# Seven products for the second pair's down projections, with operands kept in DRAM

### What is the reference?

```python
def _L0_attn_ref(x, ...):
    q = k = x @ Wqk + bqk
    v, u = silu(x @ Wv + bv), silu(x @ Wu + bu)
    q = k = elu(_heads(q))                      # 16 heads of 32
    kv = einsum('bhnd,bhne->bhde', k, _heads(v))
    out = layernorm(einsum('bhnd,bhde->bhne', q, kv) joined, ln_g, ln_b)
    return (u * out) @ Wo + bo

def _L0_ffn_ref(x, w_gate, w_up, w_down):
    gated = silu(x @ w_gate.T) * (x @ w_up.T)   # 2048 hidden
    return gated @ w_down.T

xn = layernorm(x)                               # x: 1 x 2048 x 512, fp32
x + _L0_attn_ref(xn, ...) * silu(_L0_ffn_ref(xn, ...))
```

### Which lines change?

In the first pair the split operands of every weight group, of `w_down` and of four sums of its blocks are stored to DRAM; in the second pair they are loaded from there and neither GpSimd nor ScalarE makes them again. In the second pair the down projections of steps 0 to 6 use seven products for each half of the output columns, over four sums of h's blocks (the first, T1, on VectorE, the other three on GpSimd), and their second half runs inside the up group, after its third product. `f` then holds sums in another basis, which four subtractions (`f_finish`) turn back before the last step, which stays plain. The loads of the second half of the down operands are in two parts, each with a wait of its own, and `u` is loaded a step later than before. To make room, `p1` and `bv_all` lose their tiles: the snapshot of the first product goes to `u2`. Cut to its core:

```diff
+        PART_OPS = ((A11, 2, 0), (S1, 2, 2), (S3, 2, 4), (A22, 1, 6))
+
+        def part_of(tensor, gamma, n):
+
+            op, ops, _ = PART_OPS[n]
+            return wop(tensor, gamma, op, ops)
+
+        def part_in_dram(j, lo, n):
+
+            _, ops, at = PART_OPS[n]
+            return ops_dram[j][lo][:, at * OP:(at + ops) * OP]
+
...
+        def by_seven(C):
+
+            return NCP <= C < 2 * NCP - 1
+
+        def sevens(C):
+
+            return min(max(C - NCP, 0), NCP - 1)
+
+        def sums(C, n):
+
+            return 8 * C + 6 * sevens(C) + n
+
...
+        H_SUMS = (T3, T1, T2, T4)
 
...
+            def store_ops(gamma):
+
+                for n in range(4):
+                    sp.wait_ge(w_split, splits(ring(gamma), n + 1))
+                    for lo, tensor in enumerate((wop_hi, wop_lo)):
+                        sp.dma_start(part_in_dram(gamma, lo, n), f32(part_of(tensor, gamma, n)))\
+                          .then_inc(ops_stored[gamma % 2], 16)
+
+            def load_ops(gamma, which=(1, 0, 3, 2)):
+
                 if gamma > LAST:
                     return
+                j = gamma % NG
+                for n in which:
+                    if j == K0 + 1 or j == K0 and n == 3:
+                        sp.wait_ge(v_ready, 2 * NB * 2)
+                    else:
+                        sp.wait_ge(prod_done, prods(gamma - (1 if j == K0 else 2), (5, 4, 7, 6)[n]))
+                    if j <= K0 + 1:
+                        sp.wait_ge(ops_stored[(NG - 1 - j) % 2], 16 * 8 * (NG // 2))
+                    for lo, tensor in enumerate((wop_hi, wop_lo)):
+                        sp.dma_start(f32(part_of(tensor, gamma, n)), part_in_dram(j, lo, n))\
+                          .then_inc(ops_loaded[j % 2][n], 16)
+
...
+            def store_wd(c):
+                sp.wait_ge(d_split, 2 * (c + 1))
+                for lo in range(2):
+                    if c == NCP - 1:
+                        sp.dma_start(wd_dram[lo], f32(wd[:, 2 * lo * TILE:2 * (lo + 1) * TILE])).then_inc(wd_stored, 16)
+                        continue
+                    sp.dma_start(seven_dram[c][:, lo, A11, :], f32(wd_plain(lo, 0)[:, 0:OP])).then_inc(wd_stored, 16)
+                    sp.dma_start(seven_dram[c][:, lo, A12:A22 + 1, :].rearrange("p a n -> p (a n)"),
+                                 f32(wd_plain(lo, 1))).then_inc(wd_stored, 16)
+
+            def store_ds(c):
+                sp.wait_ge(ds_split, 2 * (c + 1))
+                for lo, tensors in enumerate((xb_hi, xb_lo)):
+                    sp.dma_start(seven_dram[c][:, lo, S1:S4 + 1, :].rearrange("p a n -> p (a n)"), f32(ds_stage(tensors)))\
+                      .then_inc(ds_stored, 16)
+
+            def load_sevens(c, g_, first, last, loaded):
+
+                columns = slice(g_ * P, (g_ + 1) * P)
+                if first == A11 and last == S4:
+                    sp.dma_start(f32(wd[:, 0:2 * N_PROD * P]).rearrange("p (a n) -> p a n", n=P),
+                                 seven_dram[c].rearrange("p l a n -> p (l a) n")[:, :, columns]).then_inc(loaded, 16)
+                    return
+                for lo in range(2):
+                    sp.dma_start(f32(wd_sevens()[:, lo, first:last + 1, :]), seven_dram[c][:, lo, first:last + 1, columns])\
+                      .then_inc(loaded, 16)
+
+            def load_wd(c):
+
+                sp.wait_ge(f_ready, sums(NCP + c, 0))
+                if c == NCP - 1:
+                    for lo in range(2):
+                        sp.dma_start(f32(wd[:, 2 * lo * TILE:2 * (lo + 1) * TILE]), wd_dram[lo]).then_inc(wd_loaded, 16)
+                    return
+                if c == 0:
+                    sp.wait_ge(wd_stored, 64 * (NCP - 1) + 32)
+                    sp.wait_ge(ds_stored, 32 * (NCP - 1))
+                load_sevens(c, 0, A11, S4, wd_loaded)
+
+            def load_wd_second(c):
+
+                sp.wait_ge(f_ready, sums(NCP + c, 4))
+                load_sevens(c, 1, A11, A11, wd_loaded)
+                load_sevens(c, 1, S1, S3, wd_loaded)
+                sp.wait_ge(f_ready, sums(NCP + c, N_PROD))
+                load_sevens(c, 1, A12, A22, wd_rest_loaded)
+                load_sevens(c, 1, S4, S4, wd_rest_loaded)
+
...
+            def next_weights(gamma):
+
+                if gamma < NG:
+                    load_raw(gamma)
+                    store_ops(gamma - 2)
+                else:
+                    load_ops(gamma)
+
...
                 for c in range(NCP):
                     if c < NCP - 1:
-                        load_raw(gate(p, c + 1))
-                        load_raw(up(p, c + 1))
+                        next_weights(gate(p, c + 1))
+                    if p == 0 and c < NCP - 1:
+                        next_weights(up(p, c + 1))
+                        store_wd(c)
+                        store_ds(c)
+                        load_down(c + 1)
                     elif p == 0:
+                        store_ops(gate(0, c))
+                        store_ops(up(0, c))
                         load_wv_again()
-                        load_raw(group(1, K0))
-                        load_raw(group(1, K0 + 1))
-                    load_down(NCP * p + c + 1)
+                        load_ops(group(1, K0), (1, 0))
+                        sp.wait_ge(c22_done, up(0, c) + 1)
+                        load_bv(1)
+                        load_ops(group(1, K0), (3, 2))
+                        load_ops(group(1, K0 + 1))
+                        store_wd(c)
+                        load_wd(0)
+                    elif c >= 1:
+                        load_wd_second(c - 1)
+                        load_wd(c)
...
+                    s = c // 2
                     if p == 1 and c % 2 == 0 and 2 <= c <= 6:
 
-                        s = c // 2
                         sp.wait_ge(o_ready, NB * s)
                         sp.dma_start(half_of(ra, 0), q_dram[s]).then_inc(q_loaded, 16)
+                    if p == 1 and c % 2 == 1 and c >= 3:
+
+                        sp.wait_ge(y_stored, 16 * s)
+                        sp.dma_start(half_of(ra, 1), u_dram[s]).then_inc(u_loaded, 16)
+                    if p == 1 and c < NCP - 1:
+                        load_ops(up(p, c + 1))
+                    if p == 1 and c % 2 == 0 and 2 <= c <= 6:
+
                         sp.wait_ge(y_done, NK * s)
                         sp.dma_start(y_dram[s - 1], half_of(ra, 1)).then_inc(y_stored, 16)
-                        sp.wait_ge(y_stored, 16 * s)
-                        sp.dma_start(half_of(ra, 1), u_dram[s]).then_inc(u_loaded, 16)
-
-            sp.wait_ge(w_split, splits(ring(LAST), 4))
-            sp.dma_start(raw[:, :, :], w_o).then_inc(wo_loaded, 16)
+
...
+            def down_sums(c):
+
+                a11, a21 = raw_down[:, 0, 0:OP], raw_down[:, 0, OP:2 * OP]
+                a12, a22 = raw_down[:, 1, 0:OP], raw_down[:, 1, OP:2 * OP]
+                pool.wait_ge(d_loaded, 16 * (c + 1))
+                pool.wait_ge(w_split, splits(ring(gate(0, c + 1)), 3))
+                pool.tensor_tensor(wsum[:, 0, :], a21, a22, ALU.add).then_inc(ds_sum, 1)
+                pool.tensor_tensor(wsum[:, 2, :], a11, a21, ALU.subtract).then_inc(ds_sum, 1)
+                pool.wait_ge(ds_sum, 4 * c + 1)
+                pool.tensor_tensor(wsum[:, 1, :], wsum[:, 0, :], a11, ALU.subtract).then_inc(ds_sum, 1)
+                pool.wait_ge(ds_sum, 4 * c + 3)
+                pool.tensor_tensor(wsum[:, 3, :], wsum[:, 1, :], a12, ALU.subtract).then_inc(ds_sum, 1)
+
+            def down_sum_los(c):
+                for n in range(2):
+                    pool.wait_ge(ds_hi, 2 * c + n + 1)
+                    half_ = slice(n * TILE, (n + 1) * TILE)
+                    pool.tensor_tensor(ds_stage(xb_lo)[:, half_], wsum[:, 2 * n:2 * n + 2, :].rearrange("p a n -> p (a n)"),
+                                       f32(ds_stage(xb_hi)[:, half_]), ALU.subtract).then_inc(ds_split, 1)
+
+            def h_sums(C):
+
+                c = C - NCP
+                b12, b21, b22 = (hb[:, i, :] for i in (BLOCK_12, BLOCK_21, BLOCK_22))
+                pool.wait_ge(h_done, 3 * C + 3)
+                pool.wait_ge(ht_sum_dve, c + 1)
+                pool.tensor_tensor(h_sum(T3), b22, b12, ALU.subtract).then_inc(ht_sum, 1)
+                pool.wait_ge(h_split, h_parts(C, 1))
+                pool.wait_ge(ht_sum, 3 * c + 1)
+                pool.tensor_tensor(h_sum(T2), b22, h_sum(T1), ALU.subtract).then_inc(ht_sum, 1)
+                h_sum_los(C, range(0, 3))
+                pool.wait_ge(h_split, h_parts(C, 3))
+                pool.wait_ge(ht_sum, 3 * c + 2)
+                pool.tensor_tensor(h_sum(T4), h_sum(T2), b21, ALU.subtract).then_inc(ht_sum, 1)
+                h_sum_los(C, range(3, 4))
+
...
-                    act.wait_ge(u2_done, gamma)
-                act.activation(p1[:, :], bank[BA][:, :], ACT.Copy).then_inc(p1_done, 1)
+                    act.wait_ge(c12_done, gamma)
```

(153 more changed lines are left out.)

247 lines of the change are left out of this document (145 added, 102 removed).

### What did one profiled run look like?

How to read it: one execution, slowest core, us unless ns; L and a number is a source line. 1 busy time by engine, 2 the same in 40 slices (tenths; PEclk the granted TensorE clock), 3 DMA queues, 4 the chain that set the end, 5 groups by cost and what they waited for, 6 DMA issues and landing times.

```text
span 702.8 us, 10153 instructions
## 1 busy us (share of the span) xinstructions
PE 692.2 (98%) x3698; PEld 576.0 (82%) x3698; DVE 447.6 (64%) x685; ACT 312.6 (44%) x554; POOL 395.8 (56%) x399
## 2 busy tenths in 40 slices
PE   8999999999999999999999999999999999999997
PEld 7877888888888888887888888888888888888786
DVE  6696365646756574769564465856577566758864
ACT  3577844325254334525487642434243423523330
POOL 4688676575463765344648676555663636423341
PEclk9999999999999999999999999999999999999999
DMA  7114420511101021202046442107113410523682
GB/s 231 54 60 165 167 90 31 180 63 57 61 31 60 31 68 37 76 5 86 31 151 240 151 151 76 34 23 259 61 31 90 180 61 31 158 111 129 242 297 112
DMA packets 21761, 73.29 MB, mean 104 GB/s; under 512 B 2768, under 2 KB 2768, under 8 KB 18768
## 3 DMA queue, kind: packets, MB, share of 16 engines
q1 hardware_dynamic: 21712, 72.63, 29.6%
HBM read 54.80 MB, written 17.83 MB: 103 GB/s over the span
## 4 chain that ended last, share of the span: by engine, by line
PE 92%; DVE 5%; issue 1%; ACT 1%; DMA 1%; POOL 0%; SPq 0%; DVEq 0%; ACTq 0%
PE bank L1263 29%; PE bank L1265 29%; PE bank L1264 29%; PE bank L1427 2%; PE bank L1378 1%; PE bank L1282 1%; PE bank L1436 1%; PE bank L1389 1%; DVE hb L1090 1%; DVE xb_lo L1172 1%; DMA f<-in_x 1%; DVE g L1182 0%; DVE rb L1052 0%; DVE rb L937 0%; DVE f L1149 0%
## 5 line engine op out<-in xcount | busy, mean ns | idle before, releaser
L467 POOL TENSOR_TENSOR wop_lo<-raw,wop_hi 128x512 fp32r<-128x512 f32 x80 | 83.5, 1044 | 135.4 <-ACT wop_hi L580 133.9
L1263 PE MATMUL bank<-xt_hi,wop_hi 128*128 128x512 f32 x352 | 137.2, 390 | 2.0 <-DVE xt_lo L957 1.3
L1265 PE MATMUL bank<-xt_hi,wop_lo 128*128 128x512 f32 x352 | 137.0, 389 | 0.0
L1264 PE MATMUL bank<-xt_lo,wop_hi 128*128 128x512 f32 x352 | 137.0, 389 | 0.0
L1149 DVE TENSOR_TENSOR f<-f,bank 128x512 f32<-128x512 f32 x112 | 76.8, 687 | 69.5 <-PE bank L1265 69.4
L1263 PE MATMUL bank<-xb_hi,wop_hi 128*128 128x512 f32 x272 | 107.3, 394 | 0.5 <-DVE xb_lo L1172 0.5
L1264 PE MATMUL bank<-xb_lo,wop_hi 128*128 128x512 f32 x272 | 105.9, 389 | 0.0
L1265 PE MATMUL bank<-xb_hi,wop_lo 128*128 128x512 f32 x272 | 105.9, 389 | 0.0
L467 POOL TENSOR_TENSOR wop_lo<-wsum,wop_hi 128x512 fp32r<-128x512 f32 x80 | 102.7, 1306 | 0.0
L1265 PE MATMUL bank<-h_hi,wd_lo 128*128 128x512 f32 x256 | 99.6, 389 | 0.0
L1263 PE MATMUL bank<-h_hi,wd_hi 128*128 128x512 f32 x256 | 99.6, 389 | 0.0
(11 more groups left out here) (122 smaller groups left out, 1152.3 us busy)
## 6 DMA issues: line engine op xcount, KB each, us to landing
raw<-in_w_in SPq DMA_DIRECT2D x40, 512.0 KB, 4.0
raw_down<-in_w_down SPq DMA_DIRECT2D x16, 512.0 KB, 3.4
q_dram<-rb SPq DMA_DIRECT2D x4, 1024.0 KB, 4.9
ra<-q_dram SPq DMA_DIRECT2D x4, 1024.0 KB, 7.2
ra<-u_dram SPq DMA_DIRECT2D x4, 1024.0 KB, 4.9
y_dram<-ra SPq DMA_DIRECT2D x3, 1024.0 KB, 9.2
f<-in_x SPq DMA_DIRECT2D x8, 256.0 KB, 6.9
raw<-in_w_v SPq DMA_DIRECT2D x4, 512.0 KB, 5.2
```

The costliest lines, as they stand in the source:

```text
L467: pool.tensor_tensor(wop(wop_lo, gamma, op, ops), src, f32(wop(wop_hi, gamma, op, ops)), ALU.subtract)\
L1263: pe.matmul(out, w[0], a[0], start=first, stop=False, skip_group_check=onto)
L1264: pe.matmul(out, w[0], a[1], start=False, stop=False, skip_group_check=onto)
L1265: return pe.matmul(out, w[1], a[0], start=False, stop=last, skip_group_check=onto)
```

### How fast was the old version?

| what | value |
|---|---|
| time, median of 3 | 703.77 us (703.7 to 705.08) |
| profiled execution, its own time | 704.58 us |
| its span | 702.8 us |
| TensorE busy | 692.2 us (98%) |
| VectorE busy | 447.6 us (64%) |
| ScalarE busy | 312.6 us (44%) |
| GpSimd busy | 395.8 us (56%) |
| DMA | 73.29 MB, mean 104 GB/s |
| chain that ended last | PE 92%, DVE 5% |

### What did the forecast say?

TensorE was taken to bound the kernel, busy for all of 60 us in both loops. From 703.8 us, 9.5 us of removed matmuls came off and 2.5 us of waits and final subtractions were added: 696.8 us, range 693.8 to 704.

### What happened to the run time?

The kernel now needs 4.8% more time.

The change made the kernel slower: 738.17 us median of four executions (736.28 to 739.76) against 704.01 us before, a ratio of 1.0484 with a 95% interval of 1.0467 to 1.0501. The profiled execution has a span of 734.9 us against 702.8.

A forecast was written before the change was run, and what follows sets the result against it.

The forecast's parts named there:

- in the first pair six operations a step of at most 1.3 us on 17 of 30 us, which fits: GpSimd's added work in the first pair's steps: claimed to fit beside its busy time of 17 of 30 us.
- The waits for stores: First pair's start, where slots wait for their stores, second half's operands, and change of pairs: 2 us of new TensorE waits.
- The DMA traffic: About 7 MB a step in either pair, at 0.349 MB per us: 20 us of each 29, fits on average.
- The gain of 9.5 us: Seven of sixteen down projection products change: 42 TensorE matmuls removed at 0.227 us each, all on the path.
- VectorE: Fourteen additions into f instead of eight: 4.1 us more a step, about 23 of 29 busy, bursts absorbed.
- The end: The four last subtractions on f at the end: no more than 0.5 us.
- The strongest way to slower: Small pieces make loads late: TensorE waits some 2 us in seven steps, as much in first-pair stores; about 709 us; slower 0.21.

### Why was the prediction wrong?

The main cause of the 34 us is the making of the sums of w_down's blocks in the first pair, in the place where it stands. With nothing but these sums and the waits for them left out (six operations of GpSimd and two of ScalarE in each of seven steps; the bytes were still stored, in the same order) the kernel took 707.6 us instead of 738.2, in one execution. With them, three changes of order alone (loads and stores of weights ahead of the stores of the down operands, W_v ahead of the last stores, the layer norm's power ahead of the sums' lo parts) brought it to 710.2 us with all its work done.

**The step that failed: "in the first pair six operations a step of at most 1.3 us on 17 of 30 us, which fits."** The busy time did fit: from 240 to 280 us GpSimd was busy 29.5 of 40 us. What didn't fit was the order, and ScalarE's two roundings, which stand between GpSimd's sums and their lo parts, were given no wait. ScalarE rounds the sums only after its snapshot of the next gate group's first product, and GpSimd stood 38.7 us for this with half of the work open. What stood behind it cost TensorE 33 us in the seven intervals between down projections, in three places:

- SyncE stood 49.0 us for GpSimd's lo parts of the sums, with the next weights still to issue, and ScalarE 37.6 us for the landing of operand stores that were issued late. TensorE stood 4.7 us at the longest, and the second interval grew by 7.3 us.
- The power of the layer norm came late on GpSimd, behind these lo parts. VectorE stood 3.9 us for it twice, TensorE 4.46 us each time, and the third and fifth intervals grew by 6.7 and 8.4 us. With the issue reordered and W_v ahead, putting the power first brought the time from 718.7 to 710.2 us.
- W_v was loaded behind the last operand stores of the first pair. ScalarE stood 11.7 us for it, and the last interval grew by 9.5 us. In the kernel with the issue reordered, W_v ahead of the stores took 7.7 us off it. Without the sums W_v behind the stores cost nothing there: that interval was 42.8 us, and 43.4 before.

**The waits for stores.** The prediction named them and put 2 us there and at the change of pairs, in sum. They were real and larger, but as a link and not as the cause. With 33 MB of the stores and every wait for them left out, the kernel took 720.5 us in one execution, 17.7 us less but still 16.5 above before. With all stored and no sums, in two kernels, the first pair took 225.9 us, less than the 226.5 of before.

**The DMA traffic.** That a step's 7 MB would fit was right. The queue moved 0.350 MB per us, 512-byte pieces included, against the 0.349 assumed, and no wait of TensorE in the second pair's steps names a load.

**The gain of 9.5 us.** The mechanism held and its size was off. Six intervals of the second pair gave 6.1 us, 1.01 each where 1.36 was forecast. Most of the missing 0.35 us is a wait in each step for T4, the last of h's sums, which GpSimd makes; at 460 us two distances between matmul starts beside it are 0.38 and 0.34 us and not 0.227, 0.27 us more (weight loads of TensorE, in the change):

```profile
PEld bank L1561 <- POOL t L707: 3.1, 7, 0.5
```

**VectorE.** Fourteen additions into `f` in place of eight did no harm in those steps: VectorE was busy 31.74 of 40 us at 520 us and TensorE 39.98, as the prediction said.

**The end.** Half a microsecond was allowed, for four subtractions on `f`, and the last interval lost 4.2. It is not the subtractions: VectorE makes them just before 684.3 us, and TensorE has no stop there. The last attention now runs inside the up group, so the load of y for the output projection was issued at 662.98 us, where TensorE came to need h's product at about 668; before it was issued at 631.76 and ScalarE took y from 636.56 on. TensorE waited 3.6 us for VectorE, which stood behind y:

```profile
669.92 2.19 ACT L1046 ACTIVATE xt_hi<-ra 128x512 fp32r<-128x512 f32 x4 [17.39 <-DMA ra<-y_dram]
...
672.02 0.77 PE L1561 MATMUL bank<-xt_hi,wop_hi 128*128 128x512 f32 x1 [3.59 <-DVE hb L1341]
```

With VectorE's work on y moved behind h's products the interval was only 0.5 us shorter, and TensorE stood 3.2 us at the output projection instead. So the order on VectorE is not the cause. The landing of y probably is; no run loaded y earlier.

**The strongest way to slower** was put at 709 us, from loads late in seven steps of the second pair, 2 us each, and as much again for stores in the first. Those are 14 and 14 us, which give 703.8 - 9.5 + 28 = 722 us; 709 holds only one of them. TensorE never waited for a load in the second pair's steps, and the first pair lost 33 us where that way allowed 14.

**The worth of seven products here.** Without the sums, with the issue reordered and W_v ahead, there was no gain either: 704.9 us, 0.15% above before (0.05% to 0.25%). The 6.1 us of the six steps went to the last interval (+5.0 us there) and to the change of pairs (+4.4 us). The latter has a pause of 2.5 us within the small matmuls for K and V with no releaser in the trace; why it is there is open. The pause is not the same in every execution: two kernels that differ only behind this stage, in the last up group, had 88.7 and 85.8 us there. So how much of the 4.4 us belongs to the kernel is open too.

**The clock.** After each of the three longest stops of the first pair TensorE ran slow for a while: in the change nine distances between matmul starts behind a stop of 4.68 us (162.56 to 166.31 us) took 3.75 us in place of 9 x 0.227 = 2.04, so a stop costs more than itself. Behind another stop, of 4.46 us up to 280.02, the window has a granted clock of 0.50, the 1.2 GHz level:

```profile
276.00:280.00 4.00, 0.00 (x0) 0.00 (x0) 1.90 (x4) 0.00 (x0) 3.99 (x5) 0.86 0.57 224
280.00:284.00 4.00, 3.98 (x9) 3.14 (x10) 1.38 (x2) 2.86 (x6) 3.94 (x4) 0.50 1.00 232
```

The Trainium skill, "TensorE: Matmul & The Clock Gate", Part 1, says that the array's clock is gated to 1.2 GHz when it has been idle and goes back to 2.4 GHz under activity. These rows agree: 0.50 granted, nine matmuls recorded in 4 us, behind 4 us without any.

### What carries over to other kernels?

Free time on an engine says that work fits, not where. Before adding to a stream of instructions in fixed order work that goes from one engine to another and back, list what stands behind each of its waits, on both engines and on the engine that issues the transfers, and follow it until it closes a ring or reaches the bottleneck. A transfer that waits for a late producer belongs behind everything that is already ready. And a cure by an earlier place has to be checked for what it then runs beside.

### What did the runs show of the hardware?

GpSimd and VectorE hold each other up when both read their operands from SBUF. With GpSimd's lo parts moved into VectorE's work on h, a subtraction of VectorE with two SBUF operands took 1227 ns in the mean and not 687, a product 1151 and not 753, and GpSimd's own 1737 and not 1296; VectorE's additions from a PSUM bank kept 688 ns. In the change itself they were 873 and 973 ns, beside lo parts of `w_down` on GpSimd that took 1562 ns and not 1296. The DMA traffic is not what slows them: with the sums left out and every byte still stored they were back at 687 and 776 ns. The Trainium skill, "SBUF — State Buffer", section "SBUF: two separate sides", says that the two share a port pair as an exclusive lock, which a VectorE operation with two SBUF inputs takes part in, against a GpSimd operation that reads SBUF; the runs agree, and an operation with one operand in PSUM kept its time.

SyncE's issue of one operand store took 0.33 us at its shortest and over 1 us in bursts. Here is one of a burst, and the window of it, with a DMA share of 1.04:

```profile
158.08 1.37 SPq L396 DMA_DIRECT2D ops_dram<-wop_hi  x1
...
150.00:160.00 10.00, 7.88 (x35) 6.20 (x33) 1.82 (x3) 0.98 (x2) 3.14 (x5) 1.00 1.04 397
```
